# One-core graph and expert kernel: the attention stage in a new order of work, row sums taken with the maxima, and the residual added by transfers

**Profiler page.** How to read it: one execution, slowest core, us unless ns; L and a number is a source line. 1 busy time by engine, 2 the same in 40 slices (tenths; PEclk the granted TensorE clock), 3 DMA queues, 4 the chain that set the end, 5 groups by cost and what they waited for, 6 DMA issues and landing times.

```text
span 1166.9 us, 26687 instructions
## 1 busy us (share of the span) xinstructions
PE 801.7 (69%) x6926; PEld 634.7 (54%) x6927; DVE 821.5 (70%) x2811; ACT 564.8 (48%) x1004; POOL 532.2 (46%) x504
## 2 busy tenths in 40 slices
PE   3276776466999999924656665667573198888886
PEld 2265665363666666613555664556462066666664
DVE  6898888844888888834678777778655076666674
ACT  3356554203666666606766665665641044444442
POOL 0017666761777776741002231331133545656655
PEclk9778777657999999966887777876965599999998
DMA  9723342145443343325211330420011953333331
GB/s 290 241 83 124 135 147 83 51 143 133 96 90 82 89 91 85 69 91 199 108 73 49 135 111 37 146 74 5 34 39 39 307 122 92 88 92 85 92 85 35
DMA packets 157961, 121.69 MB, mean 104 GB/s; under 512 B 105344, under 2 KB 121614, under 8 KB 157896
## 3 DMA queue, kind: packets, MB, share of 16 engines
q1 hardware_dynamic: 139528, 83.26, 25.7%
q0 software_dynamic: 17216, 35.46, 9.0%
q10 hardware_dynamic: 1152, 2.23, 0.5%
HBM read 61.23 MB, written 47.04 MB: 93 GB/s over the span
## 4 chain that ended last, share of the span: by engine, by line
PE 42%; issue 15%; DVE 12%; ACT 7%; POOL 6%; DMA 3%; SPq 1%; ACTq 1%; DVEq 0%; POOLq 0%
PE ps L919 6%; PE ps L938 5%; PE ps L921 5%; PE ps L920 5%; PE ps L939 5%; PE ps L940 5%; POOL slots L536 4%; PE ps L1000 3%; PE ps L930 3%; PE ps L989 2%; DVE stage L1413 2%; PE ps L825 2%; ACT stage L736 1%; ACT eb L692 1%; DVE stage L1389 1%
## 5 line engine op out<-in xcount | busy, mean ns | idle before, releaser
L692 ACT ACTIVATE eb<-ps,cw 128x256 f32<-128x256 f32 (+1 forms) x392 | 205.8, 557 | 210.6 <-PE ps L921 192.5
L1342 DVE TENSOR_TENSOR adjF<-eb,adjI 128x512 f16<-128x512 f32 x274 | 191.7, 700 | 36.9 <-ACT adjI L696 28.8
L938 PE MATMUL ps<-wx,adjI 128*128 x1096 | 199.3, 220 | 0.7 <-DVE adjF L1342 0.6
L940 PE MATMUL ps<-wx,adjF 128*128 x1096 | 198.3, 219 | 0.0
L939 PE MATMUL ps<-wx,adjI 128*128 x1096 | 198.2, 219 | 0.0
L1341 DVE CAST adjI<-eb 128x512 f16<-128x512 f32 x235 | 109.1, 464 | 106.1 <-ACT eb L692 103.0
L919 PE MATMUL ps<-rows,wx 128*128 128x256 f16 (+1 forms) x392 | 126.5, 323 | 67.1 <-DMA rows<-slots 33.7
L989 PE MATMUL ps<-cw,stage 128*128 128x128 f32 x256 | 56.6, 360 | 120.4 <-DVE stage L1413 120.0
L938 PEld LDWEIGHTS ps<-wx,adjI 128*128 128x128 f16 x1096 | 107.2, 98 | 36.4 <-issue 22.1
L920 PE MATMUL ps<-rows,wx 128*128 128x256 f16 (+1 forms) x392 | 125.9, 321 | 0.0
L921 PE MATMUL ps<-rows,wx 128*128 128x256 f16 (+1 forms) x392 | 125.7, 321 | 0.0
(11 more groups left out here) (199 smaller groups left out, 1831.1 us busy)
## 6 DMA issues: line engine op xcount, KB each, us to landing
adjI<-in_adj_dram SPq DMA_DIRECT2D x32, 1024.0 KB, 5.4
eb<-ys SPq DMA_DIRECT2D x32, 256.0 KB, 5.0
adjI<-slots SPq DMA_DIRECT2D x59, 130.0 KB
slots<-padr POOLq DMA_DIRECT2D x16, 272.0 KB, 5.6
stage<-in_L_ffn_W_dram SPq DMA_DIRECT2D x3, 1024.0 KB, 9.1
slots<-padr SPq DMA_DIRECT2D x9, 288.0 KB, 2.5
slots<-padr ACTq DMA_DIRECT2D x8, 272.0 KB
rows<-slots SPq DMA_TRANSPOSE x98
```

The costliest lines, as they stand in the source:

```text
L692: last = nc.scalar.activation(place(l, hbuf(q), c), place(l, bank(q), c), ACT.Gelu, bias=bias, scale=1.0 / WS)
L938: nc.tensor.matmul(o, hhi[k][:, at:at + P], weight(l, e, own, 1, 0), start=False, stop=False)
L940: last = nc.tensor.matmul(o, hlo[k][:, at:at + P], weight(l, e, own, 1, 0), start=False, stop=(c == 3 and h == g // P - 1))
L1342: nc.vector.tensor_tensor(lo, hbuf(q), hi, ALU.subtract).then_inc(S["lo"], 1)
```

**Old kernel.**

| what | value |
|---|---|
| median of 3 executions | 1170.67 us (1166.45 to 1171.21) |
| the profiled execution | 1168.62 us, span 1166.9 us |
| granted TensorE clock, mean over the span | 0.827 |
| PE, DVE, ACT, POOL busy over the span | 69%, 70%, 48%, 46% |

**Computes.**

```python
def _L1_gnn_ref(h, adj, W, a):
    Wh = jnp.einsum('bnf,of->bno', h, W)
    s1 = Wh @ a[:F_out, 0]
    s2 = Wh @ a[F_out:, 0]
    e = jax.nn.leaky_relu(s1[:, :, None] + s2[:, None, :], negative_slope=0.2)
    e = jnp.where(adj == 0, NEG_BIG, e)
    attention = jax.nn.softmax(e, axis=-1)
    return jax.nn.elu(jnp.einsum('bij,bjf->bif', attention, Wh))
...
x = x + _L0_ffn_ref(_layernorm(x), ...)          # two rows of ys per node are added to x
x = x + _L1_gnn_ref(_layernorm(x), adj, L1_gnn_W, L1_gnn_a)
x = x + _L1_ffn_ref(_layernorm(x), ...)
```

**Modification.**

- The two expert results are no longer loaded into a buffer and added on VectorE: GpSimd issues transfers from ys that add into xs, the second of a graph after the first has landed.
- The maximum becomes a scalar_tensor_tensor whose accumulator gives the row sum; the reciprocal is taken from that, the column of ones leaves the product, and the scaling moves from VectorE to ScalarE.
- The bias reads s1 in PSUM, one short VectorE instruction fewer.
- The work between the slots is placed anew on all engines. The norm's statistics are taken two pairs ahead, and the router's scores, choice, prefix and places run one pair later than before, in the same round as its scatter, which is split 6 and 2 around the norm's power. The transposes of the norm and of the router go through banks 4 and 5, between those of the tiles, and bank 6 is left to the router.

```diff
         def av(t):
-            return ps[:, t % 2, 0:D + 1]
+            return ps[:, t % 2, 0:D]
+        def turned(q):
+            return bank(4 + (q not in (0, 3, 4)))
...
             sp.wait_ge(A["conv"], NB)
             scattered(0)
-            def graph1(i):
-                for j in range(2):
-                    load_y(2 * i + j, j)
-            graph1(0)
             load_adj(C, 0)
             load_adj(C, 1)
-            graph1(1)
             with sp.Fori(2, NP) as i:
-                graph1(i)
                 load_adj(C, i)
...
                     scatter(0, p, w)
+            def combine(i, k):
+                for j in range(2):
+                    if k == 1:
+                        pool.wait_ge(C[f"k{j}"], 16 * (i + 1))
+                    b = 2 * i + j
+                    nc.gpsimd.dma_start(xbatch(b), ys[bass.ds(b * N + k * TOK, N), :].rearrange("(p t) d -> p (t d)", t=T),
+                                        accum_op=ALU.add).then_inc(C[f"{'ky'[k]}{j}"], 16)
             def body_c(i, o):
-                if has(i + 1):
-                    norm_power(i + 1)
+                if has(i + 2):
+                    combine(i + 2, 0)
+                    combine(i + 2, 1)
                 if has(i - 1):
                     route_power(i - 1)
                 if has(i - 2):
-                    scatter(1, i - 2, o)
+                    scatter(1, i - 2, o, 0, 6)
+                if has(i + 2):
+                    norm_power(i + 2)
+                if has(i - 2):
+                    scatter(1, i - 2, o, 6, TP)
             def put_back(l, n, k):
...
+                pool.wait_ge(M[0][f"sc{k}"], 16 * (GS[0] // P) * len(range(k, NQS[0], 4)))
+            for i in range(2):
+                for k in range(K):
+                    combine(i, k)
             norm_power(0)
+            norm_power(1)
             stream(pool, body_c)
             pool.wait_ge(R[1]["tab"], 1)
             for e in range(PAD2, PAIRS + 1):
...
+            def copy_pt(b, t, q):
+                act.wait_ge(C["ptr"], 4 * b + t + 1)
+                wait(act, C["av"], 4 * b + t - 1)
+                nc.scalar.activation(part(3, t), turned(q), ACT.Copy).then_inc(C["pt"], 1)
+            def divide(b, j, t):
+                if t == 0:
+                    wait(act, C["add"], b - 1)
+                wait_alone(act, (C["rec"], 4 * b + t + 1), (C["av"], 4 * b + t + 1))
+                rec = rowb[j][:, 5 * T + t:5 * T + t + 1]
+                nc.scalar.activation(hpb[j][:, t * D:(t + 1) * D], av(t), ACT.Copy, scale=rec).then_inc(C["fin"], 1)
             def elu_exp(b, j):
...
-                        copy_pt(2 * p + 1, T - 1)
+                        copy_pt(2 * p + 1, T - 1, 7)
                     if q > 0 and has(i):
-                        copy_pt(2 * i + (q - 1) // T, (q - 1) % T)
+                        copy_pt(2 * i + (q - 1) // T, (q - 1) % T, q - 1)
+                    if q < 2 and has(p):
+                        divide(2 * p + 1, 1, T - 2 + q)
+                    if q >= 2 and has(i):
+                        divide(2 * i + (q - 2) // T, (q - 2) // T, (q - 2) % T)
                     if q == 0 and has(i + 1):
-                        mask(C, 2 * i + 2, 0, i + 1)
+                        norm(C, i + 1, 0)
                     if q == 1 and has(i):
                         wh_part(2 * i + 1, 1)
+                    if q == 1 and has(i + 1):
+                        norm(C, i + 1, 1)
+                    if q == 2 and has(i + 1):
+                        graph_x(C, i + 1, 0)
                     if q == 2 and has(p):
                         elu_exp(2 * p + 1, 1)
-                    if q == 2 and has(i + 1):
-                        norm(C, i + 1, 0)
                     if q == 3 and has(i + 1):
-                        norm(C, i + 1, 1)
-                        graph_x(C, i + 1, 0)
+                        mask(C, 2 * i + 2, 0, i + 1)
                     if q == 4 and has(i + 1):
                         graph_x(C, i + 1, 1)
                         mask(C, 2 * i + 3, 1, i + 1)
                     if q == 5 and has(i + 1):
                         wh_part(2 * i + 2, 0)
-                    if q == 5 and has(p):
+                    if q == 6 and has(p):
                         route_x(1, p, 0)
                         route_hi(1, p, 1 - o)
-                    if q == 6 and has(p):
-                        route_x(1, p, 1)
                     if q == 6 and has(i):
                         elu_exp(2 * i, 0)
+                    if q == 7 and has(p):
+                        route_x(1, p, 1)
             for j in range(2):
                 mask(C, j, j, 0)
...
-                wait(pe, C["pt"], q - 1)
+            def turn_p(i, q):
+                pe.wait_ge(C["p"], 8 * i + q + 1)
+                first = isinstance(i, int) and i == 0
+                more_g, more_r = has(i + 1), has(i - 2)
+                if q == 0:
+                    if first:
+                        pe.wait_ge(C["xt"], 1)
+                    elif more_r:
+                        pe.wait_ge(R[1]["x"], 2 * i - 2)
+                    else:
+                        pe.wait_ge(C["pt"], 8 * i - 3)
+                elif q == 1:
+                    if first:
+                        pe.wait_ge(C["xt"], 2)
+                    else:
+                        pe.wait_ge(C["pt"], 8 * i)
+                elif q == 3 and more_g:
+                    pe.wait_ge(C["xt"], 2 * i + 3)
+                elif q == 5 and more_g:
+                    pe.wait_ge(C["xt"], 2 * i + 4)
+                else:
+                    pe.wait_ge(C["pt"], 8 * i + (0, 0, 2, 1, 4, 3, 6, 7)[q])
                 for c in range(T):
-                    last = nc.tensor.transpose(ps[:, 4 + t % 2, c * P:(c + 1) * P], part(2, t)[:, c * P:(c + 1) * P],
-                                               idf[:, :])
+                    last = nc.tensor.transpose(turned(q)[:, c * P:(c + 1) * P], part(2, q % T)[:, c * P:(c + 1) * P], idf[:, :])
                 last.then_inc(C["ptr"], 1)
             def times(b, j, t):
...
+                                            whE[j][:, c * (D + 1):c * (D + 1) + D], start=(c == 0), stop=(c == T - 1))
                 last.then_inc(C["av"], 1)
             def body_c(i, o):
                 p = i - 1
                 for q in range(2 * T):
                     if has(i):
-                        turn_p(2 * i + q // T, q % T)
+                        turn_p(i, q)
                     if q == 0 and has(p):
                         times(2 * p + 1, 1, T - 1)
                     if q > 0 and has(i):
                         times(2 * i + (q - 1) // T, (q - 1) // T, (q - 1) % T)
                     if q == 0 and has(p - 1):
+                        route_scores(1, p - 1)
+                    if q == 1 and has(i + 1):
+                        graph_t(C, i + 1, 0)
+                    if q == 3 and has(i + 1):
+                        project_c(2 * i + 2, 0)
+                        graph_t(C, i + 1, 1)
+                    if q == 3 and has(p - 1):
                         route_prefix(1, p - 1)
-                    if q == 0 and has(i):
-                        project_c(2 * i + 1, 1)
-                    if q == 3 and has(i + 1):
-                        graph_t(C, i + 1, 0)
-                    if q == 4 and has(i + 1):
-                        graph_t(C, i + 1, 1)
-                        project_c(2 * i + 2, 0)
                     if q == 5 and has(p):
-                        route_t(1, p, 0, 1)
+                        route_t(1, p, 0)
                     if q == 6 and has(p):
-                        route_scores(1, p)
+                        route_t(1, p, 1)
+                    if q == 7 and has(i + 1):
+                        project_c(2 * i + 3, 1)
             graph_t(C, 0, 0)
             graph_t(C, 0, 1)
             project_c(0, 0)
+            project_c(1, 1)
             stream(pe, body_c)
             count(1)
             experts(1)
...
             def route_sums(p, w, j):
+                wait_alone(dve, (C["add"], 2 * p + j + 1))
                 for t in range(j * T, (j + 1) * T):
...
             experts(0, 12)
-            def c_combine(i, j, k):
-                b = 2 * i + j
-                if k == 0:
-                    dve.wait_ge(C[f"y{j}"], 16 * K * (i + 1))
-                else:
-                    wait_alone(dve, (C["comb"], b * K + 1))
-                nc.vector.tensor_tensor(xbatch(b), xbatch(b), yb[j][:, k * N:(k + 1) * N], ALU.add).then_inc(C["comb"], 1)
...
-                wait_alone(dve, (C["comb"], K * (2 * i + 2)))
+                wait_alone(dve, (C["y0"], 16 * (i + 1)), (C["y1"], 16 * (i + 1)))
                 graph_statistics(i)
...
+                M_, m_ = r_[:, 2 * T:3 * T], r_[:, 4 * T:5 * T]
                 dve.wait_ge(C["sum"], b + 1)
                 dve.wait_ge(C["wh"], b + 1)
                 sv = ps[:, 2:4, :].rearrange("p k (h d) -> p (k h) d", h=2)
```

(141 more changed lines are left out.)

4 lines of the change are left out of this document (removed).

**Predicted.** The prediction took the round trip between engines, no single engine, to bound the attention stage. Its terms, -40 us over eight pairs and +12 us for start and tail, gave -28 us, 1143 us, 8 times in 10 between 1108 and 1172.

**Effect.** The kernel now needs 5.2% less time.

The changed kernel took 1109.9 us (1106.9 to 1111.1), against 1170.9 us for the kernel before; the ratio is 0.948, 95% interval 0.945 to 0.951. That is 61 us less. The forecast was 28 us less, 1143 us, and the time lies near the low end of its range.

The account below looks back on a forecast made before the run.

Parts of the forecast that it names:

- What bounds the stage: Attention stage: no single engine; the round trip between engines sets the pair, stretched by blocks of other work between slots.
- The work taken off VectorE: Per attention pair: VectorE loses 5.55 us and gains eight 0.082 us accumulator reads; ScalarE gains 2.8 to 3.8 us.
- What that gives back: Attention pairs: 5 us of TensorE's 15 us wait for maxima saved, 45 to 40 us a pair, 40 us over eight.
- The floor: Attention pair after the change: PE, DVE and ACT all need 29 to 32 us of work.
- A denser TensorE gets a lower clock: Attention stage: a denser TensorE may be granted less than 0.78, so no more than 5 us a pair was taken.
- The start and the tail: Before the first norm's power: about 10 us later from ordered additions meeting adjacency loads; serial router chain at the end: perhaps 2 us more.
- The other side: Attention stage: adding transfers and GpSimd's list hold statistics, pair keeps 45 us, start costs 12 us: 1183 us; slower given 0.15.

**Why the direction was right and the size wrong.**

**The main cause.** The new order of the slots gave the gain, not the work that VectorE lost. The new order with the old work in it took 1126.4 us (ratio 0.961, 0.957 to 0.966) and cut the stretch from the first to the last maximum from 324.1 to 275.9 us. The moved work in the old order took 1176.5 us (ratio 1.007, 1.004 to 1.009) and left that stretch at 323.1 us. Both together gave 252.8 us and 1109.9 us. So in that stretch the order was worth 48 us with the old work and 70 us with the moved work, and the moved work 1 us in the old order and 23 us in the new one. Within the order the router's place is the largest piece found: with its transposes, scores, choice, prefix and places put back into their old slots alone, the changed kernel took 1157.2 us instead of 1109.9, and the stretch was 301.5 us. With the projections and the last mask sums and bias a slot later it took 1128.1 us, and the stretch was 274.6 us.

**What bounds the stage (right).** The forecast said that no engine sets the pair, but the round trip from exponential to maximum to transpose to copy, stretched by blocks of other work. With VectorE relieved of 40 us in the old order, its wait for the exponentials rose from 52.1 to 102.0 us and TensorE's wait for the maxima stayed at 120 us (121.4). One instruction that waits holds what stands behind it: with the router in its old slots VectorE stood idle 2.97 us before the router's places, waiting for the prefix, and the residual and the statistics of the pair came only after them in its list. The Trainium skill, page "PSUM — Partial Sum Buffer", section "Engine vs sequencer instructions", says of ScalarE, VectorE and GpSimd that their queues are strictly first in, first out; this trace agrees.

**The work taken off VectorE (right, 5.5 us less and 0.65 us more a pair).** In the old order the moved work left VectorE busy 40 us less over eight pairs, 5.0 us a pair against 4.9 forecast. The accumulator read takes 0.082 us and the maximum keeps its 0.69 us. The scaling takes ScalarE 0.36 us, and its busy time rose by 17 us there, 2.1 us a pair, where the forecast had 2.8 to 3.8.

**What that gives back (the step that failed).** The forecast took 5 us a pair out of TensorE's wait of 15 us a pair for the maxima, sized by the 5 us that VectorE was relieved of, 40 us over eight pairs. The stage fell by 71 us, almost 9 us a pair. The size was taken from the wrong cause: relief gave 1 us in all by itself, and the order 48 us; inside the new order the relief was worth another 23 us, as VectorE had been busy 228 of 276 us there. How the 71 us divide on TensorE, from the first to the last maximum (us; the clock is the granted one, as a share of full speed):

| kernel | stretch | TensorE busy | TensorE idle | clock |
|---|---|---|---|---|
| before | 324.1 | 205.3 | 118.8 | 0.78 |
| old order, moved work | 323.1 | 201.6 | 121.5 | 0.80 |
| new order, old work | 275.9 | 184.3 | 91.6 | 0.80 |
| changed: new order, moved work | 252.8 | 173.7 | 79.1 | 0.86 |

Idle time fell by 40 us, which is the sum that the forecast took off the wait. That this agrees is luck, since with relief alone nothing came off it. The other 32 us are busy time: about the same matmuls ran quicker, for which the forecast had no term.

What could have sized the order? One candidate is what stood idle for it, read after the fact. In the old order, of 600 to 800 us ScalarE waited 25.4 us for the norm's transposes, 15.7 for the projection, 13.4 for the router's transposes, 11.4 for the bias and 6.1 for turned tiles, together 72 us; in the changed kernel the waits for TensorE and for VectorE came to 26 us. It is no finished rule: by the same sum the new order with the old work still had 54 us and the old order with the moved work 65 us, though the first had saved 48 us of the stage and the second 1 us. Some of the rows, of before and then of after:

```profile
L611 ACT ACTIVATE xT<-ps 128x512 f32<-128x512 f32 x8 | 4.8, 597 | 25.4 <-PE ps L802 25.4
L716 ACT ACTIVATE whE<-ps 128x512 f32<-128x512 f32 x9 | 5.3, 594 | 15.7 <-PE ps L981 15.7
```

```profile
L628 ACT ACTIVATE xT<-ps 128x512 f32<-128x512 f32 x11 | 6.6, 596 | 11.7 <-PE ps L833 11.6
L747 ACT ACTIVATE upd<-ps,rowb 128x128 f32<-128x128 f32 x48 | 17.3, 361 | 6.4 <-PE ps L1050 6.0 <-DVE rowb L1467 0.4
```

The floor was in the forecast too: it had every engine at 29 to 32 us of work a pair, and the stage came to about 34 us a pair in its middle, near that floor and not half-way to it.

**A denser TensorE gets a lower clock (wrong, by its sign).** The forecast took no more than 5 us a pair because a busier TensorE might be granted a lower clock. TensorE's busy share of the stage rose from 63% to 69%, and the granted clock rose with it, from 0.78 to 0.86; the median 128x128 transpose of the tiles fell from 406 to 273 ns. At one place in the kernel before, a low clock follows an idle stretch:

```profile
701.13 1.06 PE L1000 MATMUL ps<-whE,stage 128*128 128x129 f32 x8
708.49 1.11 PE L989 MATMUL ps<-cw,stage 128*128 128x128 f32 x4 [6.30 <-DVE stage L1413]
709.39 1.92 PE L1000 MATMUL ps<-whE,stage 128*128 128x129 f32 x8
```

```profile
703.00:707.50 4.50, 0.00 (x0) 0.00 (x0) 1.73 (x14) 3.39 (x4) 0.00 (x0) 0.84 0.14 51
707.50:711.50 4.00, 3.01 (x15) 2.90 (x16) 3.54 (x20) 0.60 (x1) 0.04 (x1) 0.50 0.54 210
```

TensorE stood idle for 6.3 us, waiting for a maximum, and the work after it, to 711.5 us, ran at 0.50, the 1.2 GHz level; eight products of line 1000 take 1.92 us there and 1.06 us in the stretch at full clock before. The longest wait of TensorE for a maximum in the stage was 7.2 us before and is 3.0 us after. The Trainium skill, page "TensorE: Matmul & The Clock Gate", describes the like in the section "HAM oscillation — how this bites in real kernels", there for waits on transfers: bursts with waits between them are clocked down again and again. So part of the gain very likely feeds on itself, shorter waits and then quicker turns. How much of the 71 us is the clock's was not separated. As an estimate from the table above, quicker matmuls gave at most 32 of the 71 us directly, and at most 21 of the order's 48 us, if every one of them lay on the path.

**The start and the tail.** The forecast had 10 us more at the start, from two transfers in order beside the adjacency loads. It was 8.9 us to the first maximum, but only about half is the transfers': with the residual read and added on VectorE again the start was 35.3 us instead of 39.6, and 30.7 before. The tail's 2 us more did not come; from the last maximum to the end it took 2.6 us less, within what untouched stretches differ between traces.

**The other side.** The rival in the forecast, a pair that keeps its 45 us while the start grows, is what the moved work in the old order did: the stage unchanged, the start 7 us dearer, 1176.5 us. In the changed kernel the order changed with it, and that rival did not come about.

**What to carry to other kernels.**

Where several engines hand a tile around and none is full, look first at what each in-order engine stands idle for, and try placing the producer of that a slot or more ahead; 40 us of work taken off an engine that waited gave only more waiting here. Once the order let the engines run near their floor, the same relief was worth 23 us of the stage, so the two are to be judged together, each with the other in place and without it. A chain with several hand-overs, like this router's transposes, scores, choice, prefix and places, is worth spreading with a slot between hand-overs even if it ends a pair later: here that was 47 us of 1157.

**What the runs showed of the hardware.**

- A transfer that adds 256 KB from DRAM into SBUF cost GpSimd a median 0.87 us to issue and landed in a median 4.2 us, 9.6 us at most. The plain loads of the same size before landed in a median 5.0 us, 7.0 us at most.
- GpSimd's scatters took a larger share of the chain of waits: 4.0% of it from 590 to 860 us before, 6.8% from 587 to 797 us after. Over 692 to 727 us of the changed kernel they are 20.4% of it, about 1 us each with 0.3 us between them, the last two behind the norm's power. From the timeline of GpSimd there:

```profile
713.22 0.96 POOL L533 DMA_INDIRECT slots<-wx,posi  x1 [0.30 <-issue]
714.81 1.67 POOL L522 TENSOR_TENSOR rc<-uc,mhalf 128x8 f32<-128x8 f32 x1 [0.63 <-DVE uc L1148]
716.69 1.05 POOL L533 DMA_INDIRECT slots<-wx,posi  x1 [0.20 <-issue]
718.05 1.55 POOL L533 DMA_INDIRECT slots<-wx,posi  x1 [0.31 <-issue]
```
